# Two loads moved to ScalarE's queue, and four products put ahead of a wait, in an eight-core gated recurrence with mixture of experts

## The chip, the cores and the metric

One Trainium2 chip, all 8 of its cores. Each core runs the same program on its own part of the data, and none waits for another. The metric is the device time of one execution, in microseconds, of the slowest core. Engines are named TensorE (PE), VectorE (DVE), ScalarE (ACT), GpSimd (POOL) and SyncE (SP).

## What is computed

Inputs are 4 sequences of 1024 tokens with 128 channels, in float32. A condition vector for each sequence gives six modulation vectors. Of them `sa` and `ca` (shift and scale) act in the first block:

```python
mod = (_silu(L0_c) @ L0_wmod).reshape(L0_c.shape[0], 6, 1, -1)
sa, ca, ga, sb, cb, gb = (mod[:, 0], mod[:, 1], mod[:, 2], mod[:, 3], mod[:, 4], mod[:, 5])
h = _layernorm(x, axis=-1) * (1 + ca) + sa
x = x + ga * _L0_attn_ref(h, ...)      # the recurrence
h = _layernorm(x, axis=-1) * (1 + cb) + sb
x = x + gb * _L0_ffn_ref(h, ...)       # layer norm, 128x128 product, experts
# inside _L0_attn_ref:
x_in = silu(x @ W1 + b1); x_skip = silu(x @ W2 + b2)          # 128 -> 512
z = sigmoid(x_in @ Wz + bz); h_tilde = x_in @ Wh + bh         # 512 -> 512
h = scan of h[t] = (1 - z) * h[t-1] + z * h_tilde             # along the sequence
return (x_skip + h) @ Wo + bo
```

(In the fence the calls are cut; `ga` and `gb` are also held away from zero.) Behind it come a second modulated layer norm, a third layer norm with a 128x128 product and eight experts (128 to 512 to 128 with GELU), of which each block of tokens uses one that is fixed by its place.

## The kernel before

Each core gets half a sequence, 512 tokens that it must return, and 512 tokens ahead of them to start the recurrence from (the first half of a sequence gets zeros there and drops what they leave). The 1024 tokens are 8 tiles of 128. Weights and activations are float32 and are split for TensorE into a high and a low half in float16, so a product becomes three: high weights by high tokens, low weights by high tokens, high weights by low tokens. Accumulation is in PSUM banks of 128x512.

The order of every engine is written out by hand, and engines wait for one another on semaphores. The front, on which the change acts, goes so:

- SP's queue loads `lead` (columns of biases and the condition, and the first four tiles of tokens, 272 KB), `wmod1` (the weights of the first shift and scale, 128 KB), `w1` (256 KB) and the first quarter of `wz` (256 KB). Then SP waits for lead, and goes on with the other quarters of wz, the own tokens, `w2`, `mid`, `wh` and the rest. In the profile `wmod1` reads wmod_sb, and `w1` and `w2` both read w_raw.
- ScalarE loads its function table with a probe (`load_table`, L362), makes `silu_c` of the condition when lead is in (L463), copies shift and scale out of PSUM (L465, L467), splits w1 (`split_hi("w1")`, L366), and then turns the transposed, normalised tokens into `xm_hi` (L377, two halves) and `xm` (L381).
- VectorE makes the statistics of the tokens, normalises them to `n1`, makes w1's low half, then `xm_lo` = xm - xm_hi (L582, two halves), then the low half of the first block of wz (L530).
- GpSimd makes the inverse roots for the normalisation and splits wz (L301).
- TensorE runs eight fillers (`keep_busy`, products of constants, L865), the two modulation columns (`modulation`, L1097: waits for wmod1 and silu_c), five fillers, transposes n1 (L870), and begins the product with w1 in `front_planes_high` (L879). `front_planes_low` then adds the two other parts for the 4 output planes j: w1's low half by xm_hi (L886) and w1's high half by xm_lo (L889). Each plane's last product releases ScalarE's `front_planes` (L388), which makes xin_hi and xin of that plane.
- `gate_front(0)` (L922) then multiplies plane 0 of xin_hi with block 0 of wz: it waits for `s_w_lo["wz"]`, 1 and for `s_xin_hi`, 1. `gate_front(1)` to `(3)` follow plane by plane, each with eight high products and four with xin_lo (L926). Behind them stand the own tokens, the skip path, the hidden product, the scan, the output product and the experts.

The products of all stages behind the front run in one fixed order on TensorE.

Of the kernel before, what the change touches and what calls it, by code (L numbers as in the profile page):

```python
# [33 lines left out]
J = EXP // P  # L34
# [46 lines left out]
def build_program():  # L81
    nc = bass.Bass("TRN2", target_bir_lowering=False)  # L82

    def dram_in(name, shape):
        return nc.dram_tensor(name, shape, F32, kind="ExternalInput").ap()
# [3 lines left out]
    wmod1_d = dram_in("wmod1", [P, 2 * D])  # L89
    mid_d = dram_in("mid", [P, 4 * D + 2 * D])  # L90
    rows_d = dram_in("rows", [1, D])
    w_d = {n: dram_in(n, [P, b * c]) for n, (b, c) in WEIGHTS.items() if n not in PACKED}
    out_d = nc.dram_tensor("out", [P, N], F32, kind="ExternalOutput").ap()

    with ExitStack() as ctx:
        def sb(name, shape, dt=F32):
            return ctx.enter_context(nc.sbuf_tensor(name, shape, dt))

        def sem(name):
            return ctx.enter_context(nc.semaphore(name))  # L100
# [21 lines left out]
        wmod1, wmod2 = sb("wmod1_sb", [P, 2 * D]), packed["mid"][:, 0:4 * D]  # L122
        raw = {n: sb(f"{n}_raw", [P, b, c]) for n, (b, c) in WEIGHTS.items() if n not in PACKED}
        for n, (home, at) in PACKED.items():
            b, c = WEIGHTS[n]
# [51 lines left out]
        s_wmod1_in = sem("s_wmod1_in")  # L177
        s_lead_in, s_own_in, s_rows_in = sem("s_lead_in"), sem("s_own_in"), sem("s_rows_in")
        s_packed_in = {n: sem(f"s_{n}_in") for n in packed}
        s_raw = {n: [s_packed_in[PACKED[n][0]]] if n in PACKED else  # L180
                 [sem(f"s_raw_{n}_{k}") for k in range(PIECES.get(n, 1))] for n in WEIGHTS}
# [18 lines left out]
        s_xm, s_xm_hi, s_xm_lo = sem("s_xm"), sem("s_xm_hi"), sem("s_xm_lo")  # L200
# [20 lines left out]
        def part_cols(p):  # L221

            return slice(PARTS[p].start * P, PARTS[p].stop * P)
# [7 lines left out]
        def expert(p):  # L231

            return PARTS[p].start // SLOT_TILES
# [7 lines left out]
        def plane(j):  # L241
            return slice(j * P, (j + 1) * P)
# [21 lines left out]
        @block.sync  # L264
        def _(sp):
            def load_weight(n):
                sp.dma_start(raw[n][:], w_d[n].rearrange("p (b c) -> p b c", b=WEIGHTS[n][0])).then_inc(s_raw[n][0], 16)

            def load_piece(n, k):
                b, c = WEIGHTS[n]  # L270
                at = slice(k * b // PIECES[n], (k + 1) * b // PIECES[n])
                sp.dma_start(raw[n][:, at], w_d[n].rearrange("p (b c) -> p b c", b=b)[:, at]).then_inc(s_raw[n][k], 16)

            sp.dma_start(lead[:, 0:COLS + LEAD_TILES * D], lead_d).then_inc(s_lead_in, 16)
            sp.dma_start(wmod1[:], wmod1_d).then_inc(s_wmod1_in, 16)
            load_weight("w1")
            load_piece("wz", 0)
            sp.wait_ge(s_lead_in, 16)
            load_piece("wz", 1)
            sp.dma_start(lead[:, COLS + LEAD_TILES * D:], own_d).then_inc(s_own_in, 16)  # L280
            load_weight("w2")
            for k in range(2, J):
                load_piece("wz", k)
            sp.dma_start(packed["mid"][:], mid_d).then_inc(s_packed_in["mid"], 16)
            for k in range(2):
                load_piece("wh", k)
            sp.dma_start(bo_rows, rows_d.broadcast_to([P, D])).then_inc(s_rows_in, 16)
            for n in ("wo", "up0", "dn0", "up1", "dn1"):
                load_weight(n)
            for p in range(LAST):  # L290
                sp.wait_ge(s_out, p + 1)
                sp.dma_start(out_d[:, part_cols(p)], result[:, part_cols(p)]).then_inc(s_stored, 16)
            sp.wait_ge(s_stored, 16 * LAST)
            sp.wait_ge(s_last_stored, 16)
# [64 lines left out]
        def _(act):  # L359
            def load_table(func):  # L360

                nc.scalar.activation(table_probe[:], minus_half[:, 0:1], func)  # L362
# [90 lines left out]
            def next_gelu(p):  # L453
                act.wait_ge(s_next_psum, p + 1)
                if p == 0:
                    act.wait_ge(s_next_bias, 1)
                nc.scalar.activation(g[:, part_cols(p)], down_bank[p][:, 0:width(p)], ACT.Gelu,
                                     bias=next_bias[:, expert(p):expert(p) + 1]).then_inc(s_g, 1)

            act.wait_ge(s_half, 1)  # L460
            load_table(ACT.Silu)
            act.wait_ge(s_lead_in, 16)
# [390 lines left out]
        def _(pe):  # L853
# [28 lines left out]
            def front_planes_low():  # L882
                at = slice(0, N)
                pe.wait_ge(s_w_lo["w1"], 1)
                for j in range(J):
                    nc.tensor.matmul(bank[j][:], w_lo["w1"][:, 0, plane(j)], xm_hi[:, at], start=False, stop=False)  # L886
                    if j == 0:
                        pe.wait_ge(s_xm_lo, 2)
                    nc.tensor.matmul(bank[j][:], w_hi["w1"][:, 0, plane(j)], xm_lo[:, at], start=False, stop=True  # L889
                                     ).then_inc(s_xin_psum, 1)  # L890

# [229 lines left out]
            keep_busy(bank[6], 1)  # L1121
            front_planes_high(1)
            front_planes_low()
            gate_front(0)
            gate_front(1)
# [139 lines left out]
```

## Time and profile before

| | us |
|---|---|
| median of 3 runs (82.37 to 82.92) | 82.41 |
| the profiled execution, whole | 82.38 |
| its span on the slowest core (core 3) | 80.8 |
| spans of the 8 cores | 79.1 to 80.8 |
| TensorE busy on that core | 74.7 (92%) |
| VectorE, ScalarE, GpSimd busy | 54.0, 48.2, 20.7 |
| 5.26 MB loaded on SP's queue, share of 16 DMA engines over the span | 23.6% |

A span runs from a core's first to its last instruction; 1.58 us of the execution lie outside. Times of rows count from the start of the span. Busy shares are averages over stages with different limits: the page's slices show TensorE busy in nearly every slice behind the front, and loads nearly all in the first 23 us. So what the front costs is read from the front's own rows: which wait ends last there.

### The profile page before, as it was taken

How to read it: one execution, taken by the hardware profiler on the slowest of the kernel's cores; microseconds unless marked ns; L12 is line 12 of the kernel's file. 1: busy time of each engine (PE TensorE's matmuls, PEld its weight loads, DVE VectorE, ACT ScalarE, POOL GpSimd, SP SyncE). 2: the span in 40 equal slices, each digit the busy share in tenths (PEclk: the TensorE clock that was granted, in tenths of full speed). 3: DMA queues.
4: the chain of work that ended last, by engine and by line, in shares of the span. 5: the costliest groups of instructions: out<-in, count | busy, mean ns of one | idle time of the engine just before them, and what ended most of it. 6: DMA issues, size and time to landing. Idle time of an engine off the chain costs nothing.

```text
span 80.8 us, 2033 instructions; the slowest of 8 cores (79.1 to 80.8 us)
## 1 busy us (share of the span) xinstructions
PE 74.7 (92%) x605; PEld 51.7 (64%) x605; DVE 54.0 (67%) x155; ACT 48.2 (60%) x107; POOL 20.7 (26%) x36
## 2 busy tenths in 40 slices
PE   4959979999999999999999999999999999989950
PEld 1324644446454444454468888999999999668940
DVE  0047553999929986019999908998899999841330
ACT  3313566999030899999954740378357813974940
POOL 5007065743000000992000000345433502520000
PEclk9999999999999999999999999999999999999999
DMA  0798999989600000000000000000000000000022
GB/s 0 165 202 108 284 402 300 201 282 306 250 17 0 0 0 4 0 0 0 0 8 0 0 0 0 0 4 8 0 0 8 4 0 0 0 12 0 4 71 59
DMA packets 3035, 5.46 MB, mean 67 GB/s; under 512 B 336, under 2 KB 976, under 8 KB 3024
## 3 DMA queue, kind: packets, MB, share of 16 engines
q1 hardware_dynamic: 2880, 5.26, 23.6%
q8 instruction: 5, 0.08, 0.4%
q10 hardware_dynamic: 144, 0.07, 0.3%
q14 instruction: 6, 0.05, 0.2%
HBM read 5.06 MB, written 0.26 MB: 66 GB/s over the span
## 4 chain that ended last, share of the span: by engine, by line
PE 61%; DVE 12%; DMA 10%; issue 9%; POOL 2%; SPq 2%; DVEq 0%; ACT 0%; POOLq 0%; ACTq 0%
PE bank L860 12%; PE bank L857 12%; PE bank L856 12%; DMA wz_raw<-wz 10%; PE bank L922 9%; PE bank L1069 5%; PE bank L926 4%; DVE hs L614 2%; DVE bb L596 2%; DVE wh_raw L622 2%; POOL wz_hi L301 1%; PE bank L889 1%; DVE stats L538 1%; DVE xa L676 1%; DVE mean_var L543 1%
## 5 line engine op out<-in xcount | busy, mean ns | idle before, releaser
L856 PE MATMUL bank<-xin_hi,wh_hi 128*128 128x128 f16 (+2 forms) x64 | 15.9, 272 | 0.0
L857 PE MATMUL bank<-xin_hi,wh_lo 128*128 128x128 f16 (+2 forms) x64 | 15.9, 272 | 0.0
L860 PE MATMUL bank<-xin_lo,wh_hi 128*128 128x128 f16 (+2 forms) x64 | 15.9, 272 | 0.0
L596 DVE SCALAR_TENSOR_TENSOR bb<-bank,bh,z 128x128 f32<-128x128 f32 (+2 forms) x16 | 7.4, 465 | 6.3 <-ACT z L414 4.3
L308 POOL TENSOR_TENSOR rstd<-var_eps,minus_half 128x2 f32<-128x2 f32 (+1 forms) x10 | 7.1, 706 | 15.6 <-DVE var_eps L549 15.6
L414 ACT ACTIVATE z<-bank,lead_sb 128x128 f32<-128x128 f32 (+2 forms) x16 | 7.6, 472 | 4.3 <-PE bank L860 4.1
L860 PE MATMUL bank<-xin_lo,wz_hi 128*128 128x128 f16 (+1 forms) x48 | 9.8, 237 | 0.0
L856 PE MATMUL bank<-xin_hi,wz_hi 128*128 128x128 f16 (+1 forms) x48 | 9.8, 237 | 0.0
L857 PE MATMUL bank<-xin_hi,wz_lo 128*128 128x128 f16 (+1 forms) x48 | 9.8, 237 | 0.0
L320 POOL TENSOR_TENSOR s_lo<-wh_raw,s_hi 128x256 f16<-128x256 f32 (+1 forms) x7 | 4.3, 614 | 19.1 <-ACT s_hi L427 19.1
L865 PE MATMUL bank<-const-bfloat16-1.0 128*128 128x512 bf16 x17 | 7.5, 581 | 1.1 <-PEq L82 1.1
L314 POOL TENSOR_TENSOR xin_lo<-hs,xin_hi 128x512 f16<-128x512 f32 x4 | 4.5, 1158 | 12.3 <-ACT xin_hi L404 12.3
L860 PEld LDWEIGHTS bank<-xin_lo,wh_hi 128*128 128x128 f16 x64 | 6.3, 98 | 2.1
L416 ACT ACTIVATE a<-bank,minus_bz 128x128 f32<-128x128 f32 (+2 forms) x16 | 7.6, 474 | 0.0
L857 PEld LDWEIGHTS bank<-xin_hi,wh_lo 128*128 128x128 f16 x64 | 6.3, 98 | 2.0
L856 PEld LDWEIGHTS bank<-xin_hi,wh_hi 128*128 128x128 f16 x64 | 6.3, 98 | 1.9
L427 ACT ACTIVATE s_hi<-wh_raw 128x256 f16<-128x256 f32 (+1 forms) x8 | 2.9, 363 | 6.4 <-DVE wh_raw L622 6.4
L922 PE MATMUL bank<-xin_hi,wz_lo 128*128 128x512 f16 x16 | 6.1, 379 | 0.0
L922 PE MATMUL bank<-xin_hi,wz_hi 128*128 128x512 f16 x16 | 6.1, 379 | 0.0
L614 DVE TENSOR_TENSOR_SCAN hs<-a,bb 128x512 f32<-128x512 f32 x4 | 4.9, 1224 | 0.7 <-DVE bb L596 0.7
L538 DVE BATCH_NORM_STATS2 stats<-lead_sb 128x6 f32<-128x128 f32 x8 | 1.9, 281 | 5.1 <-DMA lead_sb<-lead 5.1
L622 DVE SCALAR_TENSOR_TENSOR wh_raw<-hs,skip 128x128 f32<-128x128 f32 (+1 forms) x12 | 4.8, 409 | 0.3 <-DVE hs L614 0.2
(136 smaller groups left out, 175.0 us busy)
## 6 DMA issues: line engine op xcount, KB each, us to landing
wz_raw<-wz SPq DMA_DIRECT2D x4, 256.0 KB, 6.5
wh_raw<-wh SPq DMA_DIRECT2D x2, 512.0 KB, 10.0
w_raw<-w SPq DMA_DIRECT2D x2, 256.0 KB, 5.9
up_raw<-up SPq DMA_DIRECT2D x2, 256.0 KB, 11.1
dn_raw<-dn SPq DMA_DIRECT2D x2, 256.0 KB, 11.2
mid_sb<-mid SPq DMA_DIRECT2D x1, 384.0 KB, 7.0
lead_sb<-lead SPq DMA_DIRECT2D x1, 272.0 KB, 3.9
lead_sb<-own SPq DMA_DIRECT2D x1, 256.0 KB, 6.0
```

The source lines that it names most:

```text
L308: nc.gpsimd.tensor_tensor(rstd[n][:, at], var_eps[n][:, at], minus_half[:, 0:len(tiles)], ALU.pow).then_inc(s_rstd[n], 1)
L314: nc.gpsimd.tensor_tensor(xin_lo[:, j, N:], xin_plane(1, j), xin_hi[:, j, N:], ALU.subtract).then_inc(s_xin_lo1, 1)
L414: nc.scalar.activation(z[:, j, at], gate_bank(grp, j), ACT.Sigmoid, scale=UNSCALE, bias=cols[:, C_BZ + j:C_BZ + j + 1]).then_inc(s_z, 1)
L416: nc.scalar.activation(a[:, j, at], gate_bank(grp, j), ACT.Sigmoid, scale=-UNSCALE, bias=minus_bz[:, j:j + 1]).then_inc(s_a, 1)
L596: nc.vector.scalar_tensor_tensor(out=bb[:, j, at], in0=hidden_bank(grp, j), scalar=bh64[:, j:j + 1], in1=z[:, j, at], op0=ALU.add, op1=ALU ...
L614: nc.vector.tensor_tensor_scan(hs[:, j, GROUPS[grp]], a[:, j, at], bb[:, j, at], state, ALU.mult, ALU.add).then_inc(s_scan, 1)
L622: nc.vector.scalar_tensor_tensor(out=out[:, j, part_cols(p)], in0=hs[:, j, GROUPS[p + 1]], scalar=UNSCALE, in1=skip[:, j, part_cols(p)], o ...
L856: nc.tensor.matmul(psum, w_hi[n][:, block, w_cols], v_hi, start=first, stop=False)
L857: nc.tensor.matmul(psum, w_lo[n][:, block, w_cols], v_hi, start=False, stop=False)
L860: return nc.tensor.matmul(psum, w_hi[n][:, block, w_cols], v_lo, start=False, stop=final)
L865: nc.tensor.matmul(psum[:], filler_weights, filler, start=True, stop=True)
L922: nc.tensor.matmul(bank[4 + j][:], w["wz"][:, i, plane(j)], xin_hi[:, i, 0:N], start=i == 0 and w is w_hi, stop=False)
```

## The change

The two transfers for wmod1 and w1 are taken out of SP's list, and ScalarE issues them as its first two instructions, ahead of its first wait and its table load. SP issues the first quarter of wz right behind lead. In `front_planes_low` the four products with w1's low half are issued one after the other, then comes the wait for `s_xm_lo`, then the four products with xm_lo. Before, the wait stood behind the first of them, and the two kinds alternated. Waits and amounts of semaphores are as before, and nothing else is changed.

```diff
--- before.py
+++ after.py
@@ -272,8 +272,6 @@
                 sp.dma_start(raw[n][:, at], w_d[n].rearrange("p (b c) -> p b c", b=b)[:, at]).then_inc(s_raw[n][k], 16)
 
             sp.dma_start(lead[:, 0:COLS + LEAD_TILES * D], lead_d).then_inc(s_lead_in, 16)
-            sp.dma_start(wmod1[:], wmod1_d).then_inc(s_wmod1_in, 16)
-            load_weight("w1")
             load_piece("wz", 0)
             sp.wait_ge(s_lead_in, 16)
             load_piece("wz", 1)
@@ -457,6 +455,8 @@
                 nc.scalar.activation(g[:, part_cols(p)], down_bank[p][:, 0:width(p)], ACT.Gelu,
                                      bias=next_bias[:, expert(p):expert(p) + 1]).then_inc(s_g, 1)
 
+            nc.scalar.dma_start(wmod1[:], wmod1_d).then_inc(s_wmod1_in, 16)
+            nc.scalar.dma_start(raw["w1"][:], w_d["w1"].rearrange("p (b c) -> p b c", b=1)).then_inc(s_raw["w1"][0], 16)
             act.wait_ge(s_half, 1)
             load_table(ACT.Silu)
             act.wait_ge(s_lead_in, 16)
@@ -884,8 +884,8 @@
                 pe.wait_ge(s_w_lo["w1"], 1)
                 for j in range(J):
                     nc.tensor.matmul(bank[j][:], w_lo["w1"][:, 0, plane(j)], xm_hi[:, at], start=False, stop=False)
-                    if j == 0:
-                        pe.wait_ge(s_xm_lo, 2)
+                pe.wait_ge(s_xm_lo, 2)
+                for j in range(J):
                     nc.tensor.matmul(bank[j][:], w_hi["w1"][:, 0, plane(j)], xm_lo[:, at], start=False, stop=True
                                      ).then_inc(s_xin_psum, 1)
 
```

On SP the head of the list, before (names are destination<-source in the profile's words; w_raw<-w ahead of the first wz is w1):

```order
L274 DMA lead_sb<-lead 128x544
L275 DMA wmod_sb<-wmod 128x256
L267 DMA w_raw<-w 128x512
L272 DMA wz_raw<-wz 128x512
L272 DMA wz_raw<-wz 128x512 [waits s_lead_in]
```

and of the change:

```order
L274 DMA lead_sb<-lead 128x544
L272 DMA wz_raw<-wz 128x512
L272 DMA wz_raw<-wz 128x512 [waits s_lead_in]
L278 DMA lead_sb<-own 128x512
L267 DMA w_raw<-w 128x512
```

The first wz piece moved up by two places, and w_raw<-w here is w2.

On ScalarE the head of the list, of the change (before, it began with the table probe, whose line number was L362; line numbers shift by two):

```order
L458 DMA wmod_sb<-wmod 128x256
L459 DMA w_raw<-w 128x512
L360 ACTIVATE table_probe<-minus_half 128x1 [waits s_half]
L463 ACTIVATE silu_c<-lead_sb 128x1 [waits s_lead_in]
L465 ACTIVATE shift<-bank 128x1 [waits s_mod1_psum]
L467 ACTIVATE scale<-bank,one_column 128x1 [waits s_half]
L364 ACTIVATE w_hi<-w_raw 128x512 [waits s_raw_w1_0]
L375 ACTIVATE xm_hi<-bank,shift,scale 128x256 [waits s_n1T_psum,s_mod1]
```

The two transfers stand ahead of everything, and the order behind them is that of before.

On TensorE, the low products of w1 in `front_planes_low` and the first wz products behind them, as a difference:

```order
-L886 MATMUL bank<-xm_hi,w_lo 128x512
-L889 MATMUL bank<-xm_lo,w_hi 128x512
-L886 MATMUL bank<-xm_hi,w_lo 128x512
-L889 MATMUL bank<-xm_lo,w_hi 128x512
-L886 MATMUL bank<-xm_hi,w_lo 128x512
-L889 MATMUL bank<-xm_lo,w_hi 128x512
-L886 MATMUL bank<-xm_hi,w_lo 128x512
-L889 MATMUL bank<-xm_lo,w_hi 128x512
+L886 MATMUL bank<-xm_hi,w_lo 128x512 x4
+L889 MATMUL bank<-xm_lo,w_hi 128x512 x4
 L922 MATMUL bank<-xin_hi,wz_hi 128x512
 L922 MATMUL bank<-xin_hi,wz_lo 128x512
```

Three of the L886 moved ahead of the first L889, which is the one that waits for xm_lo.

## Rows read from the trace of the kernel before

**Rows 1.** Spans of the cores: us from first to last instruction, mean granted clock
```profile
core 0: 79.1 us, clock 1.000
...
core 3: 80.8 us, clock 1.000
```

**Rows 2.** Timelines of cores 3 and 0, first wz product: start us, us, engine, line
```profile
13.83 0.38 PE L922 MATMUL bank<-xin_hi,wz_hi 128*128 128x512 f16 x1
...
12.08 0.38 PE L922 MATMUL bank<-xin_hi,wz_hi 128*128 128x512 f16 x1
```

**Rows 3.** Timeline of core 3, SP's issues and ScalarE's start (SPq: issuing, idle before)
```profile
1.06 0.39 SPq L274 DMA_DIRECT2D lead_sb<-lead  x1
...
1.24 1.28 ACT L362 ACT_TABLE_LOAD   x1 [1.24 <-POOL one_column L328]
...
1.50 0.42 SPq L275 DMA_DIRECT2D wmod_sb<-wmod  x1
...
1.98 0.42 SPq L267 DMA_DIRECT2D w_raw<-w  x1
...
2.44 2.97 SPq L272 DMA_DIRECT2D wz_raw<-wz  x2
...
5.09 0.20 ACT L463 ACTIVATE silu_c<-lead_sb 128x1 f32<-128x1 f32 x1 [2.36 <-DMA lead_sb<-lead]
```

**Rows 4.** Timeline of core 3, from the modulation columns to the first xin_hi
```profile
5.60 0.98 PE L1097 MATMUL bank<-silu_c,wmod_sb 128*128 128x1 f32 x4 [0.93 <-DMA wmod_sb<-wmod]
...
6.45 2.29 PE L865 MATMUL bank<-const-bfloat16-1.0 128*128 128x512 bf16 x5
...
7.75 0.63 ACT L366 ACTIVATE w_hi<-w_raw 128x512 f16<-128x512 f32 x1 [0.72 <-DMA w_raw<-w]
...
8.53 0.63 PE L870 MATMUL bank<-ident,n 128*128 128x128 f32 x2
...
9.32 1.14 ACT L377 ACTIVATE xm_hi<-bank,shift,scale 128x256 f16<-128x256 f32 x2 [0.94 <-PE bank L870]
...
12.10 0.68 DVE L530 SCALAR_TENSOR_TENSOR wz_lo<-wz_raw,wz_hi 128x512 f16<-128x512 f32 x1
...
12.32 0.38 PE L889 MATMUL bank<-xm_lo,w_hi 128*128 128x512 f16 x1 [0.78 <-DVE xm_lo L582]
...
12.79 0.69 ACT L388 ACTIVATE xin_hi<-bank,lead_sb 128x512 f16<-128x512 f32 x1 [1.42 <-PE bank L889]
```

**Rows 5.** Timeline of core 0, the same stretch
```profile
4.17 0.20 ACT L463 ACTIVATE silu_c<-lead_sb 128x1 f32<-128x1 f32 x1 [1.43 <-DMA lead_sb<-lead]
...
4.57 0.84 PE L1097 MATMUL bank<-silu_c,wmod_sb 128*128 128x1 f32 x4
...
5.27 1.25 PE L865 MATMUL bank<-const-bfloat16-1.0 128*128 128x512 bf16 x5
...
7.16 0.63 ACT L366 ACTIVATE w_hi<-w_raw 128x512 f16<-128x512 f32 x1 [1.30 <-DMA w_raw<-w]
...
7.69 1.23 ACT L377 ACTIVATE xm_hi<-bank,shift,scale 128x256 f16<-128x256 f32 x2
```

**Rows 6.** Page, 40 slices of 2.02 us: granted clock in tenths, rate of transfers
```profile
PEclk9999999999999999999999999999999999999999
...
GB/s 0 165 202 108 284 402 300 201 282 306 250 17 0 0 0 4 0 0 0 0 8 0 0 0 0 0 4 8 0 0 8 4 0 0 0 12 0 4 71 59
```

**Rows 7.** Chain that ended last on core 3: start us, us, what
```profile
2.44 7.74 DMA wz_raw<-wz
```

**Rows 8.** View of transfers, core 3: issues, KB each, median us from issue to landing
```profile
wz_raw<-wz SPq DMA_DIRECT2D x4, 256.0 KB, 6.5
...
w_raw<-w SPq DMA_DIRECT2D x2, 256.0 KB, 5.9
...
lead_sb<-lead SPq DMA_DIRECT2D x1, 272.0 KB, 3.9
...
wmod_sb<-wmod SPq DMA_DIRECT2D x1, 128.0 KB, 3.9
```

## Prediction

> **What bounds the kernel now.** I read the spans of the cores first, then for each core the start of the first product with wz, then the front of the slowest core in order of time. The run lasts as long as its slowest core: core 3 with 80.8 us, where core 0 has 79.1 [rows 1]. The kernel's own profiled time is 82.38 us, 1.58 over that span, and agrees with the median of 82.41. The first wz product (L922) starts at 13.83 on core 3 and at 12.08 on core 0 [rows 2]; what is left behind it is 80.8 - 13.83 = 67.0 and 79.1 - 12.08 = 67.0 us. So everything behind L922 costs the same on cores that start it 1.75 us apart, and the time is 1.58 + 67.0 + the latest start of L922. No later transfer or other engine takes an earlier start back, at least down to 12.08. The change touches only what lies ahead of that point, so the prediction is about the start of L922 on the slowest core.
>
> The front of core 3 goes so [rows 3, 4]. SP issues lead, wmod1, w1 and the first piece of wz at 1.06, 1.50, 1.98 and 2.44. Lead is in at 5.09, when silu_c starts, to 5.29. TensorE waits for wmod1 and starts the two modulation columns (L1097) at 5.60. Five fillers follow, 2.29 us long, and the transposes of n1 (L870) start at 8.53, 2.93 behind L1097. xm_hi (L377) starts at 9.32, 0.79 later; xm follows on ScalarE and xm_lo on VectorE; the first product with xm_lo (L889) starts at 12.32, 3.00 behind xm_hi, and L922 starts at 13.83, 1.51 behind that. 5.60 + 2.93 + 0.79 + 3.00 + 1.51 = 13.83.
>
> Two things set how long this takes. The same five fillers take 2.29 us on core 3 and 1.25 on core 0 [rows 4, 5]: 0.46 against 0.25 us for each 128x512 product. That is about what its 512 columns take at TensorE's two levels (0.43 us at 1.2 GHz, 0.21 at 2.4), though the row of the granted clock shows full speed throughout [rows 6]. Core 3 had run eight fillers and then sat idle 0.93 us before L1097; core 0's L1097, at 4.57, has no idle time in its row. And w1: its split on ScalarE (L366) is queued ahead of xm_hi. On core 0 the split begins at 7.16 and xm_hi at 7.69, 0.53 later and right behind it; there w1's landing is what xm_hi waits for [rows 5]. On core 3 the split begins at 7.75, and xm_hi could have begun at 8.28: it has 9.32 - 8.28 = 1.04 us of slack, since the transposes are later.
>
> **The change part by part.** *ScalarE issues two transfers first.* An issue takes 0.39 to 0.42 us [rows 3], so some 0.85 us are put ahead of the table load that now starts at 1.24 and lasts 1.28. It would end near 3.4 with the probe behind it; the next thing on ScalarE, silu_c, waits for lead until 5.09. The 2.36 us of idle time there cover it: 0. Were lead in before 3.4, the difference would count.
>
> *The modulation weights start with lead, not 0.44 us behind it.* On core 3 L1097 starts 0.31 behind the end of silu_c, for which wmod1 is to blame. Lower bound: wmod1 is in before silu_c and lead isn't delayed, L1097 at 5.29, -0.31. Upper bound: lead (272 KB) and wmod1 (128 KB) are fetched in turns, and lead is through only when both are, that is when wmod1 lands now. That is 0.44 later, for they are issued 0.44 apart and land 3.9 us behind their issue [rows 3, 8]; silu_c ends at 5.73, and with 0.1 to 0.2 until TensorE is released L1097 starts near 5.9: +0.3. I take the middle: lead 0.2 later, wmod1 with it, L1097 at about 5.6: 0.
>
> *w1 runs beside the first wz piece instead of ahead of it.* Both are issued near 1.5, one on each queue. Lower bound: w1 keeps the landing it has or gains the 0.48 us by which it is issued earlier, split at 7.27 to 7.75: no change on core 3, which has slack. Upper bound: the two share what the memory gives, and w1 is in only when the first wz piece is now, at 2.44 + 7.74 = 10.18 [rows 7]; the split then begins at 10.27, xm_hi at 10.80, +1.48. No row shows two queues loading at once, so I take the middle between unchanged and last, 9.0: xm_hi at 9.53, +0.21. In bytes, 272 + 128 + 256 = 656 KB had to be fetched until w1 was whole, and now up to 912 [rows 8]. Summed over the slices of 2.02 us (0, 165, 202, 108 GB/s [rows 6]), 656 KB are reached at some 5.6 us and 912 at 7.6: the rate is poor just there, and 256 KB more cost 2 us, which is why I don't take less than the middle.
>
> The Trainium skill, in "DMA: Bandwidth & Descriptors", section "Issuing engines are not separate DMA queues", says that transfers started from several engines run on the same 16 DMA engines and interleave, and that only the sequencer's issue time is saved. It speaks against this move; by it the sum would be that of the upper bounds, +0.3 and +1.48.
>
> *The four low products ahead of the wait.* Now the first one (L886) runs before the wait for xm_lo and three behind it, alternating with L889, from 12.32 to L922 at 13.83: seven steps of 0.215. Three more L886 fit into the idle 0.78 us ahead of L889 (0.65 needed), and the four L889 end 0.65 us earlier. What is late next is ScalarE: its xin_hi of plane 0 begins at 12.79, 0.47 behind the first L889, which doesn't move, and takes 0.69, to 13.48; with about 0.1 for the hand-over L922 can start at 13.58, not at 13.18. wz_lo of block 0, the other thing it waits for, ends at 12.10 + 0.68 = 12.78. So -0.25, between 0 and -0.65. Planes 1 to 3 don't come earlier in xin, for ScalarE works on each for two passes; but each plane's twelve products in gate_front last 12 x 0.215 = 2.6 us, and TensorE stays the later of the two.
>
> Sum for core 3: 0 + 0 + 0.21 - 0.25 = -0.04, 82.38 - 0.04 = 82.34; I say 82.3.
>
> **The rivals.** *B, w1 becomes the wait (slower).* Place: L366 in front of L377. For it: on core 0 the split already sets xm_hi today [rows 5]; on core 3 the slack of 1.04 is gone when the split begins after 8.79, and the gain of the products is gone too after 9.04; today's landing of the first wz piece is 10.18. Against it: a slow packet of one queue need not hold the other's. At the upper bound, +1.48 - 0.25 = +1.23, 83.6; with the split at 9.9, +1.11 - 0.25, 83.2. The rule of the Trainium skill told above would bring this rival about.
>
> *C, the queues help each other (faster).* wmod1 is there before silu_c ends, lead isn't late, w1's split begins before 8.5: -0.31 - 0.25 = -0.56, 81.8. For it: L1097 waits for wmod1 by the trace [rows 4]. Against it: lead is the first in a queue of its own now and can only lose by company.
>
> *D, the fillers run at the upper level on every core (faster still).* If L1097 comes closer behind the eight first fillers, all cores could go like core 0: from silu_c to L922 it is 12.08 - 4.17 = 7.91 us there [rows 2, 5], and 5.09 + 7.91 - 0.25 = 12.75, -1.08, 81.3. Against it: lead itself ends the idle time, and it doesn't come sooner.
>
> **How the numbers follow.** A, as summed: 0.45, its own range 81.9 to 82.9. B: 0.27, of which 0.20 above 83.2. C: 0.18, of which 0.03 under 81.6. D: 0.10. About 1% (0.82 us) is what a measurement of this kernel tells from no change, so faster is under 81.6: 0.10 + 0.03 = 0.13; slower is over 83.2: 0.20; within it 0.67. The range goes from 81.5, which leaves most of D out, to 83.5, which leaves the end of B out.
>
> **What would show it.** On the slowest core: L922 at 67.0 before the end of the span (if not, a later stage moved). L889 four times 0.215 apart, an idle TensorE of about 0.4 us behind them that xin_hi ends: the products. The wait before L1097 put down to silu_c and no longer to wmod1: the modulation weights. The wait before L366: between 7.3 and 8.8 it costs nothing on a core like core 3; later, and with xm_hi 0.53 behind it, it is rival B. Fillers of 2.29 us on the slowest core mean that D did not come. The prediction is wrong if w1 lands with the first wz piece, or if lead is later by more than 0.4.

## The result, and the profile after

The changed kernel takes 84.45 us (median of 4, 84.11 to 85.93) where the kernel before takes 82.39; the ratio is 1.023, with a 95% interval of 1.018 to 1.028. 82.3 was forecast, in a range of 81.5 to 83.5. Beside the later experiments the same kernel was timed again on another chip: 82.78 us (median of 10, 82.34 to 84.43) beside 82.12, ratio 1.005 (1.001 to 1.009); the intervals of this and the later comparisons leave out executions that were taken for disturbed, here three of 83.86 to 84.43, which the medians hold. In these three, as in all four executions on the first chip, the slowest core has a mean granted clock of 0.960 to 0.979; the other seven took 82.34 to 83.35, and in them only 2 of 56 cores are under 0.99 (in the 19 executions of the kernel before beside them, 1 of 152). The size of the loss varies, its sign does not.

The profiled execution took 84.28 us. Its cores, in the view of spans and granted clocks, answer to [rows 1]:

```profile
core 3: 82.6 us, clock 0.978
...
core 6: 82.7 us, clock 0.979
```

The time is again that of the slowest core and 1.6 us more: 84.28 - 82.7. Two cores, 3 and 6, are some 2 us longer than most, and these two alone have a mean granted clock of 0.978 and 0.979. Every core of the kernel before had at least 0.998. The page's slices, of core 6, answer to [rows 6]:

```profile
PEclk9999975999999999999999999999999999999999
...
GB/s 0 212 113 217 282 390 238 190 305 294 218 2 0 0 0 4 0 0 0 0 8 0 0 0 0 0 4 8 0 0 8 4 0 0 0 12 0 4 65 62
```

A slice is 82.7 / 40 = 2.07 us. The clock is under nine tenths in the sixth and seventh slice, 10.3 to 14.5 us, and nowhere else. The timeline of core 6 (start us, us, engine, line; in brackets the idle time ahead and its releaser) answers to [rows 2, 3, 4]; line numbers of ScalarE and GpSimd are two less than before:

```profile
1.06 0.39 SPq L274 DMA_DIRECT2D lead_sb<-lead  x1
1.06 0.41 ACTq L458 DMA_DIRECT2D wmod_sb<-wmod  x1
...
1.49 3.61 SPq L272 DMA_DIRECT2D wz_raw<-wz  x2
1.50 0.46 ACTq L459 DMA_DIRECT2D w_raw<-w  x1
...
4.79 0.20 ACT L463 ACTIVATE silu_c<-lead_sb 128x1 f32<-128x1 f32 x1 [1.24 <-DMA lead_sb<-lead]
...
5.14 0.58 PE L1097 MATMUL bank<-silu_c,wmod_sb 128*128 128x1 f32 x4 [0.55 <-ACT silu_c L463]
...
7.32 0.56 PE L870 MATMUL bank<-ident,n 128*128 128x128 f32 x2 [0.49 <-DVE n L570]
...
8.72 0.60 PE L865 MATMUL bank<-const-bfloat16-1.0 128*128 128x512 bf16 x2
...
9.36 0.62 POOL L299 TENSOR_SCALAR wz_hi<-wz_raw 128x512 f16<-128x512 f32 x1 [1.64 <-DMA wz_raw<-wz]
9.54 0.63 ACT L364 ACTIVATE w_hi<-w_raw 128x512 f16<-128x512 f32 x1 [3.38 <-DMA w_raw<-w]
...
10.07 1.00 ACT L375 ACTIVATE xm_hi<-bank,shift,scale 128x256 f16<-128x256 f32 x2
...
10.77 0.63 PE L879 MATMUL bank<-xm_hi,w_hi 128*128 128x256 f16 x4 [1.45 <-ACT xm_hi L375]
...
11.71 0.88 DVE L582 TENSOR_TENSOR xm_lo<-xm,xm_hi 128x256 f16<-128x256 f32 x2 [0.74 <-ACT xm L379]
...
12.47 1.91 PE L886 MATMUL bank<-xm_hi,w_lo 128*128 128x512 f16 x4
...
14.18 1.25 PE L889 MATMUL bank<-xm_lo,w_hi 128*128 128x512 f16 x4
...
15.71 0.38 PE L922 MATMUL bank<-xin_hi,wz_hi 128*128 128x512 f16 x1 [0.28 <-ACT xin_hi L386]
```

L922 starts at 15.71, and 82.7 - 15.71 = 67.0 us are left, as before; so the whole loss lies in the front. w1's split (L364) starts at 9.54 after 3.38 us of waiting for its transfer, 0.18 behind the first split of wz (L299), and xm_hi follows 0.53 later. TensorE is through with its fillers near 9.3 (8.72 + 0.60), waits 1.45 us for xm_hi and goes on at 10.77 (L879). From there it is slow: four L886 span 12.47 to 14.18, 0.43 us each, and the first L889 starts only at 14.18, though xm_lo is ready at 11.71 + 0.88 = 12.59. The view of stretches of core 6 (us; busy time of PE, PEld, DVE, ACT, POOL; then granted clock, DMA share, GB/s) shows why:

```profile
10.00:11.00 1.00, 0.23 (x3) 0.24 (x4) 0.69 (x1) 1.00 (x4) 0.72 (x1) 1.00 0.97 374
11.00:12.00 1.00, 1.00 (x7) 0.61 (x5) 0.29 (x1) 0.99 (x3) 0.45 (x1) 0.60 1.11 407
12.00:13.00 1.00, 1.00 (x6) 0.54 (x4) 0.97 (x3) 0.00 (x0) 0.23 (x1) 0.50 1.16 333
13.00:14.00 1.00, 1.00 (x4) 0.34 (x3) 0.19 (x1) 0.00 (x0) 1.00 (x2) 0.50 1.07 245
14.00:15.00 1.00, 1.00 (x4) 0.35 (x3) 0.00 (x0) 0.13 (x1) 0.61 (x2) 0.69 0.66 179
```

TensorE is busy for 0.23 of the stretch from 10 to 11, and right behind it the granted clock falls to 0.60 and 0.50: the level of 1.2 GHz instead of 2.4. It is back near 14.6. Core 0 had its w1 as late as core 6, and its clock didn't fall (timeline of core 0):

```profile
9.64 0.63 ACT L364 ACTIVATE w_hi<-w_raw 128x512 f16<-128x512 f32 x1 [2.94 <-DMA w_raw<-w]
...
10.87 0.60 PE L879 MATMUL bank<-xm_hi,w_hi 128*128 128x256 f16 x4 [0.58 <-ACT xm_hi L375]
...
14.14 0.38 PE L922 MATMUL bank<-xin_hi,wz_hi 128*128 128x512 f16 x1 [0.28 <-ACT xin_hi L386]
```

There the wait ahead of L879 is 0.58 us, and from w1's split to L922 it takes 14.14 - 9.64 = 4.50 us, against 15.71 - 9.54 = 6.17 on core 6. The difference of 1.67 us is the price of the clock on core 6. Without it this core would have ended near 81.0, only 0.2 above the slowest core before.

### The profile page after: what moved, and what is told of

It is laid out like the page before. It is cut to its first block, busy times and chain, and to the rows that moved or that the text cites. A ratio compares the mean times of both kernels' runs of the same rounds, so it can differ in the third digit from the quotient of the medians.

```text
span 82.7 us, 2033 instructions; the slowest of 8 cores (79.5 to 82.7 us)
## 1 busy us (share of the span) xinstructions
PE 75.2 (91%) x605; PEld 51.2 (62%) x605; DVE 53.7 (65%) x155; ACT 48.0 (58%) x107; POOL 20.6 (25%) x36
## 4 chain that ended last, share of the span: by engine, by line
PE 63%; DVE 11%; DMA 10%; issue 9%; ACT 2%; POOL 1%; ACTq 1%; DVEq 0%; POOLq 0%
PE bank L856 12%; PE bank L860 12%; PE bank L857 12%; DMA w_raw<-w 10%; PE bank L922 9%; PE bank L1069 4%; PE bank L926 4%; PE bank L886 2%; DVE hs L614 2%; DVE bb L596 2%; PE bank L879 2%; DVE wh_raw L622 2%; DVE stats L538 1%; DVE xa L676 1%; DVE mean_var L543 1%
## 5 line engine op out<-in xcount | busy, mean ns | idle before, releaser
L865 PE MATMUL bank<-const-bfloat16-1.0 128*128 128x512 bf16 x17 | 6.3, 505 | 1.1 <-PEq L82 1.1
L922 PE MATMUL bank<-xin_hi,wz_hi 128*128 128x512 f16 x16 | 6.1, 378 | 0.3 <-ACT xin_hi L386 0.3
L922 PE MATMUL bank<-xin_hi,wz_lo 128*128 128x512 f16 x16 | 6.1, 379 | 0.0
## 6 DMA issues: line engine op xcount, KB each, us to landing
wh_raw<-wh SPq DMA_DIRECT2D x2, 512.0 KB, 10.3
```

Of the source, the lines that this page charges most:

```text
L865: nc.tensor.matmul(psum[:], filler_weights, filler, start=True, stop=True)
L922: nc.tensor.matmul(bank[4 + j][:], w["wz"][:, i, plane(j)], xin_hi[:, i, 0:N], start=i == 0 and w is w_hi, stop=False)
```

## The experiments

The theory after the result: the two queues are served in turns, so w1 is in only with the first wz piece, up to 2 us later than before; where TensorE had been at its higher level and now idles in front of L879, its clock falls as well, for some 1.6 us more. The rivals: ScalarE's queue is slow whatever it shares with; the four products in front cost the time; lateness alone is the loss, and the clock a by-product.

Four kernels ran beside the kernel before on one chip (82.26 us at the least, median 83.03), the others in two groups on two other chips (medians 82.12 and 82.03).

**The products alone.** The loads stay on SyncE's queue:

```diff
-                    if j == 0:
-                        pe.wait_ge(s_xm_lo, 2)
+                pe.wait_ge(s_xm_lo, 2)
+                for j in range(J):
```

> The loads stay on SyncE's queue as before; only the four low products are put ahead of the wait. Theory (the loads carry the whole loss, the products gain a little): L922 starts some 1.25 us behind the first L889 on every core, against 1.51 before, and the time is 82.4 - 0.25 = 82.15, ratio to before 0.997. Rival (the products in front cost: ScalarE's first xin comes late because four products at the lower clock stand ahead of the first L889): 83 or more. Second rival (xin_hi ends it anyway): 82.4.

Measured: 82.87 us (median of 10), ratio 0.998 (0.992 to 1.004). From the first L889 to L922 it takes 1.30 us on six cores, against 1.51, and 1.71 and 1.72 on the two where L922 waits for wz_lo. Run again on another chip:

> Loads as before, the four low products in front, once more. Theory: L922 comes 0.2 us earlier behind the first L889 where xm_lo is last, later where TensorE is at the lower level and its four products outlast the wait; ratio 0.997 to 1.000. Rival (the products were part of the loss): 1.005 or more.

Measured: 82.13 beside 82.03 us, ratio 1.001 (0.998 to 1.005): no change. Its slowest core shows where the 0.2 us go (timeline of core 5, 80.6 us):

```profile
5.90 2.29 PE L865 MATMUL bank<-const-bfloat16-1.0 128*128 128x512 bf16 x5
...
10.77 0.96 DVE L582 TENSOR_TENSOR xm_lo<-xm,xm_hi 128x256 f16<-128x256 f32 x2 [1.91 <-ACT xm L381]
...
11.41 1.03 PE L886 MATMUL bank<-xm_hi,w_lo 128*128 128x512 f16 x4
...
12.28 1.03 PE L889 MATMUL bank<-xm_lo,w_hi 128*128 128x512 f16 x4
...
13.58 0.38 PE L922 MATMUL bank<-xin_hi,wz_hi 128*128 128x512 f16 x1 [0.28 <-ACT xin_hi L388]
```

TensorE, at the lower level in its fillers (2.29 us), comes to L886 at 11.41; xm_lo is whole at 11.73, yet the first L889 has to stand behind four L886 until 12.28. Where TensorE is late, products in front hold up the plane that ScalarE waits for.

**The loads alone.** The products alternate as before, the two loads stay on ScalarE's queue:

```diff
-                pe.wait_ge(s_xm_lo, 2)
-                for j in range(J):
+                    if j == 0:
+                        pe.wait_ge(s_xm_lo, 2)
```

> Both transfers on ScalarE's queue, the products alternate as before. Theory: the whole loss is here; w1's split starts near 9.5 on the cores whose first wz piece lands late, xm_hi 0.53 behind it, and the time is 84.4 to 84.7, 0.0 to 0.25 above the changed kernel. Rival (the products in front carry part of the loss): clearly under the changed kernel, 83.5 or less.

Measured: 84.02 us (median of 11), ratio 1.008 (1.002 to 1.013). A loss is here, if smaller than the 84.4 that was expected: in its profile w1's split starts at 9.82 on the slowest core and 0.14 behind the first split of wz, but no wait there cost the clock (split to L922 4.70 us).

**The first wz piece behind lead.** The changed kernel, with wz's first piece issued only when lead is in:

```diff
-            load_piece("wz", 0)
             sp.wait_ge(s_lead_in, 16)
+            load_piece("wz", 0)
             load_piece("wz", 1)
```

> The changed kernel, with SyncE's first wz piece put behind its wait for lead, so that w1 shares with lead and wmod1 alone. Theory (w1 is late because the first wz piece is fetched in turns with it): w1's split starts at 6 to 7.5 on all cores instead of up to 9.6, no core waits there with the clock falling, and the time is 82.0 to 82.4. It would be over that if wz itself becomes late (its split by GpSimd has to be done some 2.5 us ahead of L922). Rival (ScalarE's queue is slow for w1 whatever runs beside it): the split still starts at 8.5 to 9.6 and the time stays near 84.4.

Measured: 83.01 us (median of 4) beside 83.03, without an interval; 82.0 to 82.4 had been expected. w1's split starts at 5.7 to 7.3 on all eight cores, on the same queue of ScalarE. So the queue is not slow, and it is the company of the first wz piece that makes w1 late. The time came down to that of before and not under it. On cores 1 and 3 wz is late now (timeline of core 3):

```profile
11.10 1.23 POOL L299 TENSOR_SCALAR wz_hi<-wz_raw 128x512 f16<-128x512 f32 x2 [3.42 <-DMA wz_raw<-wz]
...
11.15 1.02 PE L889 MATMUL bank<-xm_lo,w_hi 128*128 128x512 f16 x4
...
11.83 1.04 DVE L530 SCALAR_TENSOR_TENSOR wz_lo<-wz_raw,wz_hi 128x512 f16<-128x512 f32 x1 [0.82 <-POOL wz_hi L299]
...
13.12 0.38 PE L922 MATMUL bank<-xin_hi,wz_hi 128*128 128x512 f16 x1 [0.94 <-DVE wz_lo L530]
```

L922 waits 0.94 us for wz_lo, 1.97 us behind the first L889. But the slowest core of the profile, core 4 with 81.4 us, doesn't wait for wz there. Its lead was late (timeline of core 4):

```profile
5.82 0.20 ACT L463 ACTIVATE silu_c<-lead_sb 128x1 f32<-128x1 f32 x1 [2.28 <-DMA lead_sb<-lead]
```

Its w1 was split early, at 7.09, and still its granted clock was 0.50 from 9 to 11 us, and the first L889 came at 13.18. So the clock fell there without a late w1.

**w1 behind the first wz piece, on one queue.** All loads on SyncE's queue, the two swapped, products in front:

```diff
-            load_weight("w1")
             load_piece("wz", 0)
+            load_weight("w1")
```

> One queue as before (SyncE's), but w1 put behind the first wz piece, and the products in front. Theory (what hurts is that w1 comes only with or behind the first wz piece, whatever the queue): the split starts at 7.8 to 10.3, up to 2.5 us later than before, and the time is 83.5 to 84.7, like the changed kernel. Rival (what hurts is the second queue, through lead or ScalarE's issue): 82.2 to 82.5.

Measured: 85.9 us (median of 4, 84.69 to 87.38), ratio 1.031 (1.025 to 1.036, from two of the four). No second queue is in this kernel, and it is worse than the changed one, and than the 83.5 to 84.7 that had been expected. In its profile, of 87.38 us, the split starts at 7.7 to 12.05. A late w1 is enough, without a second queue; in all four executions the clock of the slowest core fell as well, to a mean of 0.960 to 0.977.

**Only wmod1 on ScalarE's queue**, w1 back on SyncE's behind lead, products in front:

```diff
-            sp.dma_start(wmod1[:], wmod1_d).then_inc(s_wmod1_in, 16)
+            nc.scalar.dma_start(wmod1[:], wmod1_d).then_inc(s_wmod1_in, 16)
             act.wait_ge(s_half, 1)
```

> Only wmod1 on ScalarE's queue, w1 back behind lead on SyncE's, products in front. Theory: w1 is ahead of the first wz piece again, its split starts at 5.5 to 7.8 as before, and the time is that of the products alone, 82.1 to 82.4; lead is up to 0.3 later and L1097 waits for silu_c, no longer for wmod1, so nothing is gained there. Rival (wmod1 beside lead costs): 82.7 or more. Rival (wmod1 earlier gains): 81.9 or less.

Measured: 82.45 us (median of 10) beside 82.12, ratio 1.002 (0.998 to 1.005) for six of the ten executions: no change. The other four took 83.13 to 83.67, each more than any of the 19 of the kernel before (82.75 at most), and in three of them no core is under 0.995. w1's split starts at 5.6 to 7.2. On the slowest core the modulation columns wait for silu_c (timeline of core 7):

```profile
5.54 0.20 ACT L463 ACTIVATE silu_c<-lead_sb 128x1 f32<-128x1 f32 x1 [2.49 <-DMA lead_sb<-lead]
...
5.89 0.98 PE L1097 MATMUL bank<-silu_c,wmod_sb 128*128 128x1 f32 x4 [1.23 <-ACT silu_c L463]
```

The other half of the move is without use, and that it is harmless isn't shown: silu_c starts at 4.74 on average over the eight cores of this profile, against 4.31 in that of the products alone, so lead comes some 0.4 us later in one execution of each.

**The clock, by more fillers.** The changed kernel, TensorE kept at work through the wait:

```diff
-            keep_busy(bank[6], 2)
+            keep_busy(bank[6], 6)
             front_planes_high(0)
```

> The changed kernel with six fillers instead of two behind the second pair of transposes, so that TensorE works on while it waits for xm_hi. Theory (on the slowest cores 1.6 us of the loss is TensorE's clock, which falls to half in that wait): the granted clock of the cores with a late w1 stays near 1.00 from 11 to 15 us, split to L922 is about 4.5 us there instead of 6.1, and the time is 82.8 to 83.3. Rival (the clock is a by-product, and w1's lateness alone is the loss): 84.4 as the changed kernel, with xm_hi to first L889 still 4.1 us.

Measured: 83.68 us (median of 9), ratio 1.007 (1.000 to 1.015). And beside the changed kernel itself, on another chip:

> The changed kernel once more, beside the next ones on one chip. Theory (w1 in turns with the first wz piece, then the clock): w1's split starts 0.1 to 0.3 us behind the first split of wz on every core, up to 9.8; where TensorE was at the higher level before it waited for xm_hi, the granted clock falls and split to L922 is 6.1 us, elsewhere 4.5. Time 84.1 to 84.6. Rival (the loss was an accident of one chip): 82.2 to 83.

> The changed kernel with six fillers instead of two behind the second pair of transposes, again, now beside the changed kernel itself. Theory (the clock's fall is most of the loss): on cores with a split after 9 us the granted clock stays near 1.00 and split to L922 is 4.5 to 4.9; time 0.7 to 1.5 us under the changed kernel. Rival (the lateness alone): same time as the changed kernel.

Measured: 82.78 us for the changed kernel (above), 83.67 with the fillers, ratio 1.016 (1.010 to 1.021). The expectation for the time failed: the fillers cost more than they gave. The one on the cores did not: in the two profiles with fillers the six cores whose split starts after 8.7 us (2, 4, 6 of the first, 0, 5, 6 of the second) take 4.5 to 5.0 from split to L922; none takes 6.1. What they cost shows on a core with an early w1 (timeline of core 2 of the second, the slowest with 82.1 us):

```profile
6.66 0.63 ACT L364 ACTIVATE w_hi<-w_raw 128x512 f16<-128x512 f32 x1
...
7.87 0.68 PE L870 MATMUL bank<-ident,n 128*128 128x128 f32 x2 [0.49 <-DVE n L570]
...
9.58 2.45 PE L865 MATMUL bank<-const-bfloat16-1.0 128*128 128x512 bf16 x6
...
11.87 0.60 PE L879 MATMUL bank<-xm_hi,w_hi 128*128 128x256 f16 x4
...
15.13 0.38 PE L922 MATMUL bank<-xin_hi,wz_hi 128*128 128x512 f16 x1 [0.28 <-ACT xin_hi L386]
```

w1 is split at 6.66, but six fillers of 2.45 us stand in front of L879 until 11.87. This core's clock had fallen already at 8 us (0.58 in the stretch from 8 to 9, 0.50 from 9 to 11), ahead of these fillers and not for w1. As for the changed kernel, six of its ten executions there took 82.34 to 82.82, and in them 2 of 48 cores have a mean clock under 0.99; in its profiled one, of 83.35 us, no core is under 0.99 either, w1's split starts no later than 9.11, and the four cores with a split after 8 us take 4.5 to 5.3 from there to L922. The fall that was expected of them did not come, and the median is the rival's. This profile's slowest core is late for another reason (timeline of core 7):

```profile
5.39 0.20 ACT L463 ACTIVATE silu_c<-lead_sb 128x1 f32<-128x1 f32 x1 [1.85 <-DMA lead_sb<-lead]
```

w1 is split early there, at 7.06; but lead is late, the five fillers behind it take 2.29 us, the lower level's time, and the first L889 comes at 13.50.

**A late split without any change to a transfer.** Loads and queue as before, products in front, four more copies on ScalarE (into a tile that is overwritten later) ahead of w1's split:

```diff
+            act.wait_ge(s_raw["w1"][0], 16)
+            for j in range(J):
+                nc.scalar.activation(skip[:, j], raw["w1"][:, 0], ACT.Copy)
             split_hi("w1")
```

> All loads on SyncE's queue as before, products in front; w1's split on ScalarE is held back by four more copies of w1 into a tile that is written later, 4 x 0.57 = 2.3 us, so it starts at 8 to 10 on all cores without any change to a transfer. Theory (lateness of w1's split, and TensorE's clock in the wait behind it): on cores whose transposes ran at the higher level (L870 near 7) the granted clock falls and split to L922 is about 6.1 us, on the others 4.5; time 84 to 84.7. Rival (lateness alone): split to L922 4.5 on all cores, 9.9 + 4.5 + 67.0 + 1.6 = 83.0. Rival (it was the second queue): 82.2.

Measured: 84.08 us (median of 4, 82.78 to 84.31) beside 82.03, ratio 1.017 (1.007 to 1.028, from two of the four). In its execution of 82.78 no core's mean clock is under 0.99; in the other three, of 83.93 to 84.31, the slowest core has 0.976 to 0.979. In the profile, of 84.31 us, seven cores take 4.5 to 4.9 us from split to L922, and core 6 takes 5.8 (timeline and stretches of core 6; TensorE's line numbers are three higher in this kernel and the next, so L882 is the L879 of before, and L925 the L922):

```profile
8.46 0.60 PE L868 MATMUL bank<-const-bfloat16-1.0 128*128 128x512 bf16 x2
...
9.96 0.61 ACT L366 ACTIVATE w_hi<-w_raw 128x512 f16<-128x512 f32 x1
...
11.17 1.01 PE L882 MATMUL bank<-xm_hi,w_hi 128*128 128x256 f16 x4 [2.12 <-ACT xm_hi L377]
...
15.78 0.38 PE L925 MATMUL bank<-xin_hi,wz_hi 128*128 128x512 f16 x1 [0.28 <-ACT xin_hi L388]
```

```profile
10.00:11.00 1.00, 0.00 (x0) 0.00 (x0) 0.31 (x1) 1.00 (x4) 0.96 (x2) 0.77 1.05 407
11.00:12.00 1.00, 0.83 (x5) 0.60 (x6) 0.60 (x1) 1.00 (x4) 0.06 (x1) 0.50 1.09 380
12.00:13.00 1.00, 1.00 (x5) 0.57 (x4) 0.86 (x2) 0.39 (x1) 0.64 (x1) 0.50 1.08 273
```

Its TensorE idles 2.12 us ahead of L882 (11.17), and the clock goes to 0.50. The theory wanted this of every core whose transposes ran early; it is one in eight here, on the one with the longest wait. Cores 0 and 5 waited 1.74 and 1.64 us there, with transposes at 6.50 and 6.59, and kept their clock (timeline and stretch of core 0):

```profile
10.23 0.60 PE L882 MATMUL bank<-xm_hi,w_hi 128*128 128x256 f16 x4 [1.74 <-ACT xm_hi L377]
```

```profile
9.00:10.00 1.00, 0.00 (x0) 0.00 (x0) 0.26 (x1) 1.00 (x4) 0.00 (x0) 1.00 0.82 162
```

**The same late split with eight fillers** instead of two behind the transposes:

> The same late split, with eight fillers instead of two on TensorE behind the second pair of transposes, so that it works through the wait. As the split is late on every core, the fillers hold up no core much. Theory (the clock's fall is a term of its own): no core's granted clock falls between 9 and 15 us, split to L922 is 4.5 to 4.9 on all of them, and the time is 83.0 to 83.4, some 1 us under the late split without fillers. Rival (the clock doesn't matter): as without fillers.

Measured: 83.68 us (median of 4, 83.39 to 84.56), ratio 1.023 (1.016 to 1.030). In none of the four executions has a core a mean clock under 0.995, so the fall is gone; the expectation for the clock held, that of 83.0 to 83.4 for the time did not. Core 1 had early transposes and a late split like core 6 above (timeline):

```profile
7.79 1.91 PE L868 MATMUL bank<-const-bfloat16-1.0 128*128 128x512 bf16 x8
...
9.67 0.61 ACT L366 ACTIVATE w_hi<-w_raw 128x512 f16<-128x512 f32 x1
...
10.88 0.60 PE L882 MATMUL bank<-xm_hi,w_hi 128*128 128x256 f16 x4 [1.18 <-ACT xm_hi L377]
...
14.14 0.38 PE L925 MATMUL bank<-xin_hi,wz_hi 128*128 128x512 f16 x1 [0.28 <-ACT xin_hi L388]
```

Split to L922: 4.47 us, against 5.82. The time is not clear of that of the late split alone (the intervals overlap): on the slowest core, core 4 with 82.3 us, TensorE was at the lower level (its five fillers took 2.29 us), and behind the eight fillers L882 starts 2.33 us after xm_hi, where it is 0.69 on core 1.

**Three fillers instead of five** behind the modulation columns, products in front, as a try at a kernel that beats both:

```diff
             modulation()
-            keep_busy(bank[0], 5)
+            keep_busy(bank[0], 3)
```

> The products in front, loads as before, and three fillers instead of five behind the modulation columns. On cores where TensorE is at the lower level there (five fillers 2.29 us) the transposes start 0.85 us earlier, near when n1 is ready. Theory (the slowest core is one with late lead and a slow TensorE): 81.4 to 81.9. Rival (with fewer fillers TensorE stays at the lower level through the w1 products, and gives it back): 82.2 or more.

Measured: 82.60 us (median of 10), ratio 1.004 (1.000 to 1.008), the rival's way. Nine of ten executions now have one or more cores at 0.98 or less. On core 3 of the profile TensorE waits 0.82 us ahead of the transposes, and the stretch from 8 to 10 has a clock of 0.50. No kernel of these beats the one before.

## Why the prediction was wrong

Its steps, in order:

- **Everything behind L922 costs 67.0 us.** Right: 67.0 on cores 3 and 6 of the changed kernel (82.6 - 15.56 and 82.7 - 15.71).
- **ScalarE's issues cost nothing.** Right: silu_c still waits 1.24 us for lead on core 6.
- **L1097 at 5.6, no change.** The sign of lead's delay was right, its size nearer the upper bound of 0.44: silu_c starts at 4.75 on average over the eight cores, against 4.36 before. On core 6 L1097 waits for silu_c, as foreseen. It doesn't set the loss in this profile: core 6's transposes start at 7.32, against 8.53 in [rows 4]. In the profile on the other chip it does, with silu_c at 5.39 on the slowest core.
- **w1's split at 9.0.** This term was taken too small. On core 6 it starts at 9.54, on core 0 at 9.64, on core 3 at 9.45: late in the interval of 7.27 to 10.27. Other cores had 6.7 to 8.7. Of eight draws the time takes the worst, so the middle of the bounds was the wrong value to take. The bytes were the right sign: w1 lands 0.18 to 0.36 us behind the first wz piece on all eight cores, where before it landed 0.61 to 2.85 us ahead of it. The Trainium skill's "DMA: Bandwidth & Descriptors", section "Issuing engines are not separate DMA queues", has the transfers of several issuers interleave, and the traces agree.
- **xm_hi to the first L889: 3.00 us, carried over unchanged.** This is the step that failed. It was measured on a core where TensorE had no wait ahead of L879. On core 6 it is 14.18 - 10.07 = 4.11, on core 3 14.25 - 9.99 = 4.26, since TensorE idles for w1 and its clock falls. With w1's term at 9.54 and the rest as predicted the sum would be 14.33, a time of 82.9, inside the range; this step took it out.
- **L889 to L922 1.26 us.** On core 0 it is 1.30 and on core 6 1.53, where TensorE was still at the lower level. As -0.25 on the time, it failed: the products alone measure 0.998 (0.992 to 1.004) and 1.001 (0.998 to 1.005), as TensorE is the late one on the slowest cores.

For core 6: 9.54 + 0.53 + 4.11 + 1.53 = 15.71. The prediction's 9.0 + 0.53 + 3.00 + 1.26 makes 13.79. Of the 1.92 us between them 0.54 are w1's, 1.11 lie in front of L889 and 0.27 behind it, where the clock was low. The clock's own price in front of L889 is larger: core 0, which kept its clock, took 12.84 - 10.18 = 2.66 from xm_hi to L889 and not 3.00.

Rival B had the mechanism, with a chance of 0.27 and 83.6 us at its upper bound; it too lacked the clock. The sign of being wrong that the prediction named, w1 landing with the first wz piece, came. The page "TensorE: Matmul & The Clock Gate" of the Trainium skill, in its section 'Part 1: The HAM clock gate (the "warmup" mystery)', has the array's clock gated to half its rate where TensorE was not busy before. The 0.50 in the stretches of core 6 agrees with that, behind a stretch in which TensorE was busy for 0.23; core 0 of the late split kept 1.00 behind one of 0.00, so not every such stretch costs the clock. Rival D looked at the same clock in the other place only, as a gain at the fillers.

Why the wait costs the clock on some cores and not on others isn't settled. Ahead of the first product with w1 the cores that lost it had waited 1.28 (core 3), 1.45 (core 6), 1.88 and 4.37 (cores 1 and 6 of w1 behind wz) and 2.12 us (core 6 of the late split). Among those that kept it are waits of 0.58 (core 0), 1.18 (core 1 with eight fillers), 1.64 and 1.74 (cores 5 and 0 of the late split), so the length of that wait doesn't decide alone. The work and the waits ahead of it differed too: the core with 1.18 had eight fillers in a row before, the cores with 1.64 and 1.74 had no wait ahead of the modulation columns, where core 6 beside them had 0.99; and core 2 of the second kernel with four more fillers lost the clock behind waits of 1.03 us at L1097 and 0.49 at L870. None of this was separated out.

The price of the clock is read from cores and executions that lost it beside others that didn't. No kernel here kept the clock and lowered the time with it, so that such a kernel would win the loss back is argued and not shown. The changed kernel lost 2% on the first chip and 0.5% on another; the slowest core had lost its clock in four executions of four there and in three of ten here. Why less often here stays open.

## What to carry to other kernels

A transfer put on a second queue didn't come sooner here, where the first queue had work for the same engines: it took turns with what it used to stand ahead of. So ask which of the two is needed first. When a change can make TensorE wait, price the wait with the clock that can fall behind it, not only with its length. Over eight cores, take a term with a wide spread near its upper bound, as the slowest core sets the time.

## What had not been expected of the hardware

A wait of 1.3 to 1.5 us ahead of L879 was followed by some 3.4 us at a granted clock of 0.50 on two of eight cores, 1.67 us of time on core 6; waits of 1.64 and 1.74 us in the late split left no mark. And fillers are no cure where TensorE may already be at the lower level: six of them took 1.47 us on a core at the higher level and 2.45 at the lower one.
